# Two fp32r parts, two heads stacked in the array, and one maximum over two PSUM banks, in an attention kernel

## The chip, the cores and the metric

The kernel runs on one core of a Trainium2 chip. The metric is the device time of one execution in microseconds; lower is better. The core has TensorE (PE), VectorE (DVE), ScalarE (ACT), GpSimd (POOL) and SyncE (SP), which here issues all DMAs. The engines run their own instruction streams and meet at semaphores.

## The reference, cut to what matters

```python
xn = layernorm(x)                                  # x: (4, 2048, 256)
x = x + L0_attn(xn) + L0_ffn(xn)
xn = layernorm(x)
x = x + L1_attn(xn) + L1_ffn(xn)

# L0_attn: B, S, H, hd = 4, 2048, 16, 16
q, k, v = split(xn @ w_qkv.T)                      # per head 16 channels
q, k = rope(q), rope(k)
scores = einsum('bhqd,bhkd->bhqk', q, k) / sqrt(hd)
attn = softmax(scores, axis=-1)                    # over 2048 keys
out = einsum('bhqk,bhkd->bhqd', attn, v) @ w_out.T + b_out
```

L1_attn is a linear recurrence over the sequence, the two feed-forward parts are small dense layers. The change concerns L0_attn: 4 x 16 = 64 heads, each with 2048 x 2048 scores of depth 16, in float32.

## The kernel before, in words

There are three stages, parted by `end_phase`, where all engines meet.

**First dense stage** (`run_dense` over `SEG1`, 16 chunks of 512 tokens): normalisation, q, k and v, the rotation of q and k, and the first feed-forward part. The rotated q and k of 128 channels lie in `r_cos[j]`, j = 0 to 3. They are split into three bfloat16 parts: `split_hi` (ACT, L747), `remainder` (DVE, L977), `split_mid` (ACT, L752), `low` (POOL, L1201 to L1203). SP stores the parts to `scratch_q` and `scratch_k` (L373). On DVE, `remainder(0)` and `remainder(1)` stand ahead of the normalisation of the next chunk (`norm`), `remainder(2)` and `remainder(3)` behind it. POOL ends its chunk with `low(2)`, `low(3)` and the difference for the next chunk.

**Attention stage** (L583 to L657 on PE). A head's q and k come back as stacks of 96 rows: six products of parts (high x high, high x mid and so on), each 16 rows deep, so that one bfloat16 matmul of depth 96 gives a score in nearly float32. Every score is computed twice. `max_scores` (L587) computes a tile of 128 queries x 512 keys into one of four PSUM banks (banks 3 to 6), and `maxima` (DVE, L1011) reduces each bank to its row maximum. The maxima of a head, negated, split into two parts and transposed in four small DVE steps (`shift_rows`, L1016), are written by SP as two further rows of the q stack (`load_neg`, L398, 8 DMAs per head). Then `scores` (L596) computes the transposed scores, 128 keys x 512 queries with the shift inside, 98 rows deep, into one of three banks (0 to 2). `exponentials` (ACT, L798) turns them into `probs`, and `weigh` (L603) multiplies two tiles of `probs` with v in float32: 8 matmuls in four column strips of 32, all into bank 7.

The order is written out by hand in `head` (L640). A head has 16 tiles (kt). For each tile, PE issues `max_scores` and `scores` in turn for c = 0 to 3. The maxima run ahead: at slot kt of head j, PE works on tile kt + 4 of head j + 1, or at kt of 12 and above on tile kt - 12 of head j + 2. In odd tiles `weigh` for the pair before stands behind c = 1. Ahead of the loop 20 tiles of maxima run alone (L633), with two `merge_weights` between them; the last 20 tiles of scores have no maxima beside them. PE executes its instructions in order. `max_scores` c waits for `mx_free[c]`, so the four banks come free one by one. PE waits for the shift rows once per head, at its start (L641). SP's order per head is: store the output of the head before, the 8 shift rows, and at the head's end the 12 stack loads for the head three further.

**Last dense stage** (`SEG3`): output projection, the recurrence, the second feed-forward part, in fp32r matmuls (L532).

## Time and profile before

| | |
|---|---|
| median of 3 runs | 4193.63 us (4192.41 to 4196.5) |
| span of the profiled execution | 4191.7 us |
| PE busy | 3821.5 us (91%) |
| DVE busy | 3517.2 us (84%) |
| ACT busy | 2513.4 us (60%) |
| POOL busy | 773.6 us (18%) |
| first maxima matmul of attention starts | 522.3 us |
| last maxima matmul starts | 3339.7 us |
| last scores matmul starts | 3392.6 us |

The span is that of one profiled execution and times inside it count from its start. Busy time of PE is a union of matmul spans, which overlap in the pipeline: a share near 100% does not say that more could not be issued. What an engine waited for is written behind its group as idle time and releaser. The granted clock is a share of 2.4 GHz, so 1.00 is the high level and 0.50 the low one.

### The profile page before, as it was taken

Reading aid. Unit: us, or ns where it says so; the run is one execution under the profiler, and the core shown is the slowest. Engines: PE = TensorE matmul, PEld = TensorE weight load, DVE = VectorE, ACT = ScalarE, POOL = GpSimd, SP = SyncE. Lnnn points to the kernel's source line nnn. Section 1 sums busy time; section 2 is a strip of 40 time slices with the busy share of each in tenths; the row PEclk is TensorE's granted clock in tenths of the full one; section 3 lists DMA queues with packets and bytes.
Section 4 is the critical chain, followed back from the end, with each engine's and each line's share of the span. In section 5 each row is a group of like instructions: output and inputs, shape, how many; then the busy total and the mean of one; then the engine's idle time right before and its main releaser. Section 6 shows DMA issues by size and latency. Waiting matters only on the chain.

```text
span 4191.7 us, 65869 instructions
## 1 busy us (share of the span) xinstructions
PE 3821.5 (91%) x20944; PEld 1720.1 (41%) x20944; DVE 3517.2 (84%) x6409; ACT 2513.4 (60%) x4810; POOL 773.6 (18%) x480
## 2 busy tenths in 40 slices
PE   6777699999999999999999999999999968787775
PEld 4555423333333333333333333333333337666664
DVE  6777598888888888888888888888888728888886
ACT  2333247777777777777777777777777734333332
POOL 5666510000000000000000000000000015555655
PEclk9898879999999999999999999999999989998997
DMA  3222210000000000000000000000010021111100
GB/s 115 88 87 84 77 56 19 19 26 18 25 19 18 26 18 19 26 18 25 19 18 26 18 19 26 18 25 19 18 26 18 11 63 41 41 43 56 41 30 21
DMA packets 119548, 144.96 MB, mean 35 GB/s; under 512 B 32423, under 2 KB 93095, under 8 KB 119203
## 3 DMA queue, kind: packets, MB, share of 16 engines
q1 hardware_dynamic: 119459, 143.96, 11.5%
q8 instruction: 33, 0.54, 0.1%
q14 instruction: 56, 0.46, 0.0%
HBM read 91.96 MB, written 51.38 MB: 34 GB/s over the span
## 4 chain that ended last, share of the span: by engine, by line
PE 66%; issue 12%; POOL 10%; ACT 4%; POOLq 4%; DVE 3%; DVEq 1%; DMA 1%; SPq 0%; ACTq 0%
PE psum L615 23%; PE psum L593 21%; PE psum L600 20%; ACT probs L804 2%; POOL o L1286 2%; POOL r_cos L1199 2%; POOLq L1198 2%; PE psum L532 1%; POOL o_lo L1256 1%; POOL x_in L1206 1%; POOLq L1268 1%; POOLq L1270 1%; ACT o_head L724 1%; POOL a_raw L1246 1%; DVE o L1165 1%
## 5 line engine op out<-in xcount | busy, mean ns | idle before, releaser
L1013 DVE TENSOR_REDUCE max_part<-psum 128x1 f32<-128x512 f32 x4096 | 2512.5, 680 | 318.2 <-PE psum L593 318.2
L804 ACT ACTIVATE probs<-psum 128x512 f32<-128x512 f32 x4096 | 2069.4, 626 | 739.6 <-PE psum L600 739.6
L593 PE MATMUL psum<-k_stk,q_stk 96*128 96x512 bf16 x4096 | 1572.1, 384 | 26.5 <-DMA k_stk<-scratch_k 22.9
L600 PE MATMUL psum<-q_stk,k_stk 98*128 98x512 bf16 x4096 | 1554.7, 380 | 18.7 <-ACT probs L804 14.8
L615 PE MATMUL psum<-probs,v_head 128*32 128x512 f32 x8192 | 985.0, 598 | 1.1 <-ACT probs L804 1.1
L593 PEld LDWEIGHTS psum<-k_stk,q_stk 96*128 96x128 bf16 x4096 | 400.1, 98 | 849.5 <-issue 447.4
L600 PEld LDWEIGHTS psum<-q_stk,k_stk 98*128 98x128 bf16 x4096 | 395.7, 97 | 643.6 <-ACT probs L804 376.2
L1232 POOL COPY v_head<-v_all 128x256 f32 (+1 forms) x64 | 25.6, 402 | 2681.4 <-ACT o_head L724 2681.4
L615 PEld LDWEIGHTS psum<-probs,v_head 128*32 128x32 f32 x8192 | 213.8, 109 | 435.2 <-issue 434.8
L724 ACT ACTIVATE parts<-r_cos 128x512 bf16<-128x512 f32 x128 | 79.1, 630 | 322.8 <-POOL r_cos L1199 283.8
L506 PE MATMUL psum<-ident,xn 128*128 128x128 f32 x256 | 60.6, 412 | 164.6 <-DVE xn L937 164.3
L1286 POOL TENSOR_TENSOR o<-q,state 128x512 f32<-128x512 f32 x64 | 124.1, 1968 | 24.8 <-DVE state L1161 24.8
L513 PE MATMUL psum<-xn_t,w_qk 128*128 128x512 f32 x256 | 115.5, 604 | 6.0 <-DMA wf_v<-in_wf_v 6.0
L506 PEld LDWEIGHTS psum<-ident,xn 128*128 128x128 f32 x256 | 46.7, 212 | 175.0 <-DVE xn L937 125.9
L881 ACT ACTIVATE aw<-aw 128x32 f32<-128x32 f32 x16 | 3.7, 229 | 182.4 <-DVEq L1131 182.3
L724 ACT ACTIVATE o_hi<-o 128x2048 fp32r<-128x2048 f32 x16 | 30.6, 1913 | 131.9 <-DVE o L1165 131.9
L532 PE MATMUL psum<-w_hi_o,o_hi 128*128 128x256 f32 x256 | 74.4, 291 | 36.0 <-POOL o_lo L1256 20.3
L1165 DVE SCALAR_TENSOR_TENSOR o<-gate,o 128x2048 f32<-128x2048 f32 x16 | 66.6, 4165 | 38.2 <-POOL o L1286 38.2
L1197 POOL TENSOR_TENSOR r_sin<-r_sin,sin_t 128x512 f32<-128x512 f32 x64 | 82.2, 1285 | 82.3 <-DVE r_sin L975 82.3
L1203 POOL TENSOR_TENSOR parts<-r_cos,parts 128x512 bf16<-128x512 f32 x64 | 74.1, 1158 | 88.1 <-ACT parts L724 86.9
L1199 POOL TENSOR_TENSOR r_cos<-r_cos,r_sin 128x512 f32<-128x512 f32 x64 | 85.2, 1332 | 9.6 <-issue 0.9
L1256 POOL TENSOR_TENSOR o_lo<-o,o_hi 128x2048 fp32r<-128x2048 f32 x16 | 73.3, 4579 | 67.2 <-ACT o_hi L724 67.2
(145 smaller groups left out, 3690.9 us busy)
## 6 DMA issues: line engine op xcount, KB each, us to landing
q_stk<-scratch_q SPq DMA_DIRECT2D x384, 64.0 KB, 2.2
k_stk<-scratch_k SPq DMA_DIRECT2D x384, 64.0 KB, 2.2
scratch_q<-parts SPq DMA_DIRECT2D x32, 384.0 KB, 2.9
scratch_k<-parts SPq DMA_DIRECT2D x32, 384.0 KB, 3.0
scratch_o<-o_head SPq DMA_DIRECT2D x256, 34.0 KB
x_in<-in_x SPq DMA_DIRECT2D x16, 512.0 KB, 3.6
scratch_x<-x_in SPq DMA_DIRECT2D x16, 512.0 KB, 2.9
q_stk<-neg_t SPq DMA_DIRECT2D x512, 1.0 KB, 1.7
```

The lines of the kernel that those rows point to most:

```text
L513: last = mm(dst, weights[:, kt, cols], moving[:, kt, offset:offset + CH], start=(kt == 0), stop=(kt == n_k - 1))
L532: last = mm(dst, stationary(i, k).bitcast(F32R), moving(m, k).bitcast(F32R), start=(n == 0), stop=(n == len(pairs) - 1))
L593: mm(psum[:, NST + c, :], q_stk[j][0:ROWS, tile * P:(tile + 1) * P], k_stk[j][0:ROWS, c * 512:(c + 1) * 512], start=True, stop=True).then_ ...
L600: mm(psum[:, n % NST, :], k_stk[j % 3][0:ROWS + 2, kt * P:(kt + 1) * P], q_stk[j % 3][0:ROWS + 2, c * 512:(c + 1) * 512], start=True, stop ...
L615: last = mm(psum[32 * c:32 * c + 32, 7, :], v_head[j % 3][:, kt, :], probs[kt % NP][:, c * 512:(c + 1) * 512], start=(kt == 0), stop=(kt = ...
L724: return nc.scalar.activation(dst, src, ACT.Copy)
L804: nc.scalar.activation(probs[kt % NP][:, c * 512:(c + 1) * 512], psum[:, n % NST, :], ACT.Exp, scale=HD ** -0.5).then_inc(st_free[n % NST], 1)
L1013: v.tensor_reduce(max_part[g_off % 3][:, tile, c:c + 1], psum[:, NST + c, :], AX.X, ALU.max)\
L1165: v.scalar_tensor_tensor(o2[:, :, :].rearrange("p j t -> p (j t)"), gate2[:, :, :].rearrange("p j t -> p (j t)"), 1.0, o2[:, :, :].rearran ...
L1199: g_.tensor_tensor(r_cos[j][:, :], r_cos[j][:, :], r_sin[j][:, :], ALU.add).then_inc(rot_ready, 1)
L1256: g_.tensor_tensor(o2_lo[:, :, :].bitcast(F32R), o2[:, :, :], o2_hi[:, :, :], ALU.subtract).then_inc(o2_ready, 1)
L1286: last = g_.tensor_tensor(o2[:, j, :], q2[c % 2][:, j, :], state[c % 2][:, j, :], ALU.mult)
```

## The change

q and k are split into two fp32r parts (the high one rounded by ACT, the low one subtracted by POOL); `remainder` and `split_mid` go. A stack has 48 rows (three products) and 50 with the shift rows. Two heads lie in one stack, at rows 0 and 64, so that their matmuls use different halves of the array. A unit of work is now half of the queries of two heads instead of all queries of one; there are again 64 units of 16 tiles. A tile of maxima is two matmuls for each of two heads, in two neighbouring banks per head; DVE reduces both banks of a head in one instruction, half of the keys, with one semaphore pair per head instead of per bank. The order on PE changes: maxima of head 0, two scores, maxima of head 1, and the same again for the second bank of each head; `weigh` stands after the first half of an odd tile. The shift rows take 16 DMAs per unit, and their four small DVE steps are spread over two tiles. Stacks are double buffered by pair of heads; v is copied once per pair. The scratch tensors hold float32.

```diff
-NPARTS = 3
-ROWS = 6 * HD
+NPARTS = 2
+ROWS = 3 * HD
+NU = 64
...
-        NSTK, NP, NST = 3, 4, 3
-        q_stk = [sb(f"q_stk{j}", [P, S], BF16) for j in range(NSTK)]
-        k_stk = [sb(f"k_stk{j}", [P, S], BF16) for j in range(NSTK)]
-        v_head = [sb(f"v_head{j}", [P, KT, 2 * HD]) for j in range(NSTK)]
+        NSTK, NOUT, NP, NST = 2, 3, 4, 3
+        q_stk = [sb(f"q_stk{j}", [P, S]) for j in range(NSTK)]
+        k_stk = [sb(f"k_stk{j}", [P, S]) for j in range(NSTK)]
+        v_head = [sb(f"v_head{j}", [P, 2, KT, 2 * HD]) for j in range(NSTK)]
...
-        mx_full, mx_free = sems("mx_full", 4), sems("mx_free", 4)
+        mx_full, mx_free = sems("mx_full", 2), sems("mx_free", 2)
...
+        def max_head(c):
+            return c % 2
+        def max_chunk(s, c):
+            return 2 * (s % 2) + c // 2
+        def score_head(c):
+            return 1 - c % 2
...
+            def load_neg(turn, j):
+                sp.wait_ge(shift_stage, turn * (PERIOD * 4) + 4 * (j + 1))
+                q0 = query_column(j)
+                for head in range(2):
                     for half in range(2):
...
+                        for quad in range(4):
+                            base = 32 * quad + KT * half + KT // 2 * head
+                            sp.dma_start(dst[:, quad], neg_t[j % 3][base:base + KT // 2, :]).then_inc(neg_loaded[j % 3], 16)
...
+            def max_scores(turn, u, tile, c):
+
+                if u % 2 == 0 and tile == 0 and c == 0:
+                    pe.wait_ge(stk_loaded[buffer(u)], (turn * (PERIOD // 4) + (u // 4 + 1)) * (12 * 16))
+                head, bank = max_head(c), NST + 2 * max_head(c) + c // 2
+                if c // 2 == 0:
+                    pe.wait_ge(mx_free[head], turn * (PERIOD * KT) + (KT * u + tile + OPEN))
+                rows = slice(64 * head, 64 * head + ROWS)
+                q0, k0 = query_column(u) + tile // 2 * P, max_chunk(tile, c) * 512
+                last = mm(psum[:, bank, :], q_stk[buffer(u)][rows, q0:q0 + P].bitcast(F32R),
+                          k_stk[buffer(u)][rows, k0:k0 + 512].bitcast(F32R), start=True, stop=True)
+                if c // 2 == 1:
+                    last.then_inc(mx_full[head], 1)
...
+                    for half in range(2):
+                        if more:
+                            max_scores(turn, u, tile, 2 * half)
+                        scores(turn, j, kt, 2 * half)
+                        scores(turn, j, kt, 2 * half + 1)
+                        if more:
+                            max_scores(turn, u, tile, 2 * half + 1)
+                        if half == 0 and kt % 2:
                             if kt > 1:
                                 weigh(turn, j, kt // 2 - 1)
                             elif j > 0:
                                 weigh(turn, j - 1, KT // 2 - 1)
...
-                def split_mid(j):
-                    act.wait_ge(rem_ready, turn * (4 * NC) + (4 * c + j + 1))
-                    copy(parts[j][:, 1, :], r_cos[j][:, :]).then_inc(mid_ready, 1)
...
-                def remainder(j):
-                    dve.wait_ge(hi_ready, turn * (4 * NC) + (4 * c + j + 1))
-                    v.tensor_tensor(r_cos[j][:, :], r_cos[j][:, :], parts[j][:, 0, :], ALU.subtract).then_inc(rem_ready, 1)
...
+            def maxima(turn, u, tile, head):
+                dve.wait_ge(mx_full[head], turn * (PERIOD * KT) + (KT * u + tile + 1))
+                row, half = KT // 2 * head + tile // 2, tile % 2
+                bank = NST + 2 * head
+                v.tensor_reduce(max_part[u % 3][:, row, half:half + 1], psum[:, bank:bank + 2, :], AX.XY, ALU.max)\
+                    .then_inc(mx_free[head], 1)
...
+            def tile_maxima(turn, u, tile):
+                for head in range(2):
+                    maxima(turn, u, tile, head)
+                    if tile < 2 and u > 0:
+                        shift_rows(turn, u - 1, 2 * tile + head)
```

## Rows read from the trace of the kernel before

**Rows 1.** The page: busy tenths of PE in 40 slices, and the granted clock.
```profile
PE   6777699999999999999999999999999968787775
...
PEclk9898879999999999999999999999999989998997
```
**Rows 2.** Windows view of the loop: us, busy per engine (count), clock, DMA share, GB/s.
```profile
572.50:3340.40 2767.90, 2756.00 (x16049) 943.08 (x16049) 2469.82 (x4265) 2050.72 (x4077) 24.53 (x61) 1.00 0.08 21
```
**Rows 3.** Timeline, two tiles: start us, duration us, engine, line, operation, count.
```profile
2002.96 0.38 PE L600 MATMUL psum<-q_stk,k_stk 98*128 98x512 bf16 x1
2003.27 1.92 PE L615 MATMUL psum<-probs,v_head 128*32 128x512 f32 x16
...
2005.13 0.39 PE L593 MATMUL psum<-k_stk,q_stk 96*128 96x512 bf16 x1
...
2005.56 3.68 DVE L1013 TENSOR_REDUCE max_part<-psum 128x1 f32<-128x512 f32 x6 [0.58 <-PE psum L593]
...
2005.57 0.38 PE L593 MATMUL psum<-k_stk,q_stk 96*128 96x512 bf16 x1
...
2008.72 0.64 PE L615 MATMUL psum<-probs,v_head 128*32 128x512 f32 x4
```
**Rows 4.** Groups of the page: busy us, mean ns of one, idle before and its releaser.
```profile
L1013 DVE TENSOR_REDUCE max_part<-psum 128x1 f32<-128x512 f32 x4096 | 2512.5, 680 | 318.2 <-PE psum L593 318.2
L804 ACT ACTIVATE probs<-psum 128x512 f32<-128x512 f32 x4096 | 2069.4, 626 | 739.6 <-PE psum L600 739.6
```
**Rows 5.** Timeline, first 20 tiles: weight loads that DVE releases one by one.
```profile
549.39 0.11 PEld L593 LDWEIGHTS psum<-k_stk,q_stk 96*128 96x128 bf16 x1 [0.49 <-DVE max_part L1013]
...
549.99 0.11 PEld L593 LDWEIGHTS psum<-k_stk,q_stk 96*128 96x128 bf16 x1 [0.49 <-DVE max_part L1013]
```
**Rows 6.** Source view of L1023: duration in ns, min, median, max.
```profile
L1023 DVE TENSOR_REDUCE neg_max<-max_part x64: 206/209/219, 564.0 to 3341.3; 128x16 f32<-128x64 f32 x64
```
**Rows 7.** Timeline, last stage: fp32r matmuls of 512 columns, and of 256 after a pause.
```profile
3608.23 0.39 PE L532 MATMUL psum<-xn_hi,w_lo_k 128*128 128x512 f32 x1
3608.46 0.39 PE L532 MATMUL psum<-xn_hi,w_hi_k 128*128 128x512 f32 x1
...
3611.23 0.39 PE L532 MATMUL psum<-w_hi_out,a_hi 128*128 128x256 f32 x1 [0.51 <-POOL a_lo L1251]
3611.46 0.28 PE L532 MATMUL psum<-w_lo_out,a_hi 128*128 128x256 f32 x1
```
**Rows 8.** Windows view, 4 us each, columns as in rows 2.
```profile
526.00:530.00 4.00, 4.00 (x8) 0.73 (x7) 4.00 (x8) 0.00 (x0) 0.00 (x0) 0.50 0.50 140
...
3612.00:3616.00 4.00, 2.34 (x20) 2.14 (x18) 3.96 (x5) 1.91 (x1) 0.65 (x1) 1.00 0.00 0
3616.00:3620.00 4.00, 3.94 (x16) 2.48 (x17) 3.61 (x9) 0.85 (x2) 3.90 (x1) 0.67 0.00 0
```
**Rows 9.** Timeline at the low clock level, start of the loop.
```profile
573.73 0.63 PE L600 MATMUL psum<-q_stk,k_stk 98*128 98x512 bf16 x1
...
574.15 0.63 PE L593 MATMUL psum<-k_stk,q_stk 96*128 96x512 bf16 x1
...
574.82 0.69 DVE L1013 TENSOR_REDUCE max_part<-psum 128x1 f32<-128x512 f32 x1 [0.16 <-PE psum L593]
```
**Rows 10.** Timeline: the first shift rows, from the transpose to the first scores.
```profile
566.04 0.20 DVE L1031 STREAM_TRANSPOSE neg_t<-neg_hl 128x32 bf16<-128x32 bf16 x1
...
566.27 5.07 SPq L404 DMA_DIRECT2D q_stk<-neg_t  x8
...
572.49 0.58 PE L593 MATMUL psum<-k_stk,q_stk 96*128 96x512 bf16 x1 [0.83 <-DMA q_stk<-neg_t]
```
**Rows 11.** Timeline of one chunk of the first dense stage, its end.
```profile
258.05 0.63 ACT L724 ACTIVATE parts<-r_cos 128x512 bf16<-128x512 f32 x1 [2.73 <-DVE r_cos L979]
...
258.76 2.38 POOL L1203 TENSOR_TENSOR parts<-r_cos,parts 128x512 bf16<-128x512 f32 x2 [4.59 <-ACT parts L724]
```
**Rows 12.** Waits view, whole span: us in total, times, longest us.
```profile
POOL parts L1203 <- ACT parts L724: 86.9, 32, 4.6
```

More of the change, by code:

```diff
@@ L87, in build @@
         r_sin = [sb(f"r_sin{j}", [P, CH]) for j in range(4)]
-        parts = [sb(f"parts{j}", [P, NPARTS, CH], BF16) for j in range(4)]
+        parts = [sb(f"parts{j}", [P, NPARTS, CH]) for j in range(4)]
         r_gate = [sb(f"r_gate{i}", [P, 512]) for i in range(2)]
@@ L599, in scores @@
                 pe.wait_ge(st_free[n % NST], score_count(turn, n) + OPEN)
[L600 to L601 removed]
+                rows = slice(64 * score_head(c), 64 * score_head(c) + ROWS + 2)
+                q0 = query_column(j) + c // 2 * 512
+                mm(psum[:, n % NST, :], k_stk[buffer(j)][rows, kt * P:(kt + 1) * P].bitcast(F32R),
+                   q_stk[buffer(j)][rows, q0:q0 + 512].bitcast(F32R), start=True, stop=True).then_inc(st_full[n % NST], 1)
             def weigh(turn, j, pair):
@@ L638, in _, with unit @@
             pe.wait_ge(w12_free, 2)
-            def head(turn, j):
-                pe.wait_ge(neg_loaded[j % 3], (turn + j // 3) * 128 + 128)
+            def unit(turn, j):
+                pe.wait_ge(neg_loaded[j % 3], (turn * (PERIOD // 3) + (j // 3 + 1)) * (16 * 16))
                 for kt in range(KT):
-                    g_off, tile = max_tile(j, kt)
-                    for c in range(4):
-                        if exists(turn, g_off):
-                            max_scores(turn, g_off, tile, c)
-                        scores(turn, j, kt, c)
-                        if c == WEIGH_AT and kt % 2:
+                    u, tile = max_tile(j, kt)
+                    more = exists(turn, u)
+                    for half in range(2):
[6 more added lines that the diff above has]
+                        if half == 0 and kt % 2:
                             if kt > 1:
@@ L653, in head @@
                                 weigh(turn, j - 1, KT // 2 - 1)
-            run_heads(pe, head)
+            run_units(pe, unit)
             weigh(LOOP, 3, KT // 2 - 1)
@@ L832, in _ @@
             split_weight("ffn")
-            run_heads(act, head)
+            run_units(act, unit)
             copy_output(LOOP, 3)
@@ L1032, in shift_rows, with unit @@
                 last.then_inc(shift_stage, 1)
-            def tile_maxima(turn, g_off, tile):
-                for c in range(4):
-                    maxima(turn, g_off, tile, c)
-                    if tile == 0 and g_off > 0:
-                        shift_rows(turn, g_off - 1, c)
+            def tile_maxima(turn, u, tile):
+                for head in range(2):
+                    maxima(turn, u, tile, head)
+                    if tile < 2 and u > 0:
+                        shift_rows(turn, u - 1, 2 * tile + head)
             for tile in range(KT + AHEAD):
                 tile_maxima(0, tile // KT, tile % KT)
-            def head(turn, j):
+            def unit(turn, j):
                 for s in range(KT):
@@ L1052, in head @@
                                 shift_rows(turn, g_off - 1, stage)
-            run_heads(dve, head)
+            run_units(dve, unit)
             dve.wait_ge(tanh_alpha, 1)
@@ L1238, in _ @@
                                  ALU.subtract).then_inc(weights_split, 1)
-            run_heads(pool, head)
+            run_units(pool, unit)
             end_phase(pool, 2)
```

171 lines of the change are left out of this document (77 added, 94 removed).

## Prediction, made before the change was run

> **What bounds the kernel now.** I read the slices of the page first, to find the stages: the long flat stretch is attention, with PE at nine tenths and a full TensorE clock, between two dense stages [rows 1]. The windows view puts PE at 2756 of 2768 us there [rows 2], but matmul spans overlap, so the bound is read from start times, not from busy time. The timeline shows the pattern. Two tiles of 128 rows (one `weigh` in every two tiles) take 5.45 us, from the `weigh` at 2003.27 to the one at 2008.72 [rows 3]. The 16 matmuls of scores and of maxima start 0.218 us apart, which is 3.49 us. The `weigh` puts 2.17 us between the last score and the next matmul, 1.95 more than that spacing. The sum is 5.44 us, so PE's stream is full. DVE's reductions (680 ns each [rows 4], 0.60 apart where nothing holds them [rows 5]) need 8 x 0.60 = 4.8 us of the 5.45, and ACT 8 x 0.505 = 4.0 (2069.4 us over 4096 [rows 4]). DVE waited 318.2 us in 505 goes, all for L593 [rows 4]: that is the `weigh`, during which no maxima tile is filled. The other three of the four banks let DVE catch up. The loop holds 1004 tiles with maxima in 2768 us: 502 x 5.45 = 2736, and 62 head changes at about half a us each.
>
> **The reductions.** Eight of 512 elements per two tiles become four of 1024. The reduction of 64 elements takes 209 ns [rows 6], that of 512 takes 680, so 1.05 ns an element and 680 + 512 x 1.05 = 1.22 us for one of 1024. Back to back they would start 0.60 + 0.54 = 1.14 us apart, 4.56 us per two tiles instead of 4.8. A pattern over two banks is in no row; from 1.1 to 1.3 us covers it. So little is saved in DVE's own work, 0.24 us in 5.45.
>
> **The matmuls.** fp32r matmuls of 512 columns start 0.23 us apart, bf16 ones 0.218 [rows 7]. If two heads in different halves of the array run together, the 16 cost 8 x 0.23 = 1.84 us instead of 3.49; if not, 3.7. Row stacking is in no row; these are its two ends. The nearest row is the `weigh`: 16 records of 512 columns in four column strips fit in 1.92 us [rows 3], so strips do overlap. I take stacking as working. The Trainium skill (TensorEngine Tiling (Array Packing), Theoretical Speedup) gives up to 2x for two tiles of at most 64 rows; by it PE's need falls to 1.84 + 1.95 = 3.8 us in two tiles, without it it is 5.6. Neither figure sets the time below.
>
> **The waits, which set it.** PE's order in a tile becomes M0a, S0, S1, M1a, (`weigh` in odd tiles), M0b, S2, S3, M1b, where M is a matmul of maxima, 0 and 1 the head, a and b the two banks. M0a waits for DVE to have reduced head 0 of the previous tile, M1a for head 1. One semaphore now covers two banks, so there is one buffer per head where there were four independent banks. M0b stands behind M1a on PE. So DVE cannot begin tile k before M0b(k), M0b(k) cannot start before M1a(k), and M1a(k) waits for DVE's last reduction of tile k-1. The work of DVE and the refill by PE then follow each other, and in odd tiles the `weigh` lies inside the gap. Queued behind the waiting M1a are the `weigh`, M0b and both later scores, so ACT waits too.
> Even tile at full clock: two reductions, 1.14 + 1.22 = 2.36; M1a to M0b 0.2 (0 if they start together, 0.23 if one after the other); matmul start to reduction start 0.43 (2005.13 to 2005.56 [rows 3]); weights of an fp32r matmul not hidden after a pause 0.11 (0.39 against 0.28 for the next of the same shape [rows 7]). Sum 3.10 us.
> Odd tile: 2.36 + 0.23 + 1.95 + 0.43 + 0.11 = 5.08 us. Two tiles: 8.2 us instead of 5.45. No cover is left: DVE and PE wait for each other and ACT's 4.0 us fit easily.
> Doubling DVE's speed would not save it: with today's 512-element times, 2 x (0.60 + 0.68) + 3.5 = 6.1 us, still more than 5.45.
> The Trainium skill (TensorE: Matmul & The Clock Gate, Part 2) says that PE may pull weight loads ahead but that matmuls stay in program order; that is what keeps M0b behind M1a. It also (TensorEngine Tiling (Array Packing), Key Properties) has a change of tiling mode drain the array. The trace has this change already around every `weigh` and its cost is in the 1.95 us [rows 3].
>
> **The clock.** In the first 20 tiles, where DVE sets the pace and a matmul starts each 0.60 us, the granted clock is 0.50, PE's low level of 1.2 GHz [rows 8]. It also fell in dense work after a pause (3612 to 3620, granted 1.00 and then 0.67 [rows 8]). In the new pattern the even tiles are about as sparse as that first stretch (some 1.0 us of streaming in 3.1, beside 0.218 in 0.60), and the odd ones, with their `weigh`, are much denser. At the low level matmuls start 0.43 apart and a reduction starts 0.67 after its matmul [rows 9]; the `weigh` becomes 1.95 x 0.43/0.218 = 3.85. Even tile 2.36 + 0.43 + 0.67 + 0.11 = 3.57, odd 2.36 + 0.43 + 3.85 + 0.67 + 0.11 = 7.42: 11.0 us. Low activity in even tiles should lower the clock, the dense odd tiles raise it, so I take half of the time at each level: 9.6 us.
>
> **The shift rows.** Per unit 16 small DMAs instead of 8, on SP's queue, behind the store of the last output and before the stack loads. Eight take 5.07 us to issue and PE started 6.25 us after the transpose's end (566.24 to 572.49) [rows 10]. The last stage moves from tile 0 to tile 1 of the next unit but one, leaving two tiles of time. Sixteen: 0.2 + 6.25 + 5.07 = 11.5, then 0.25 to M1a: 11.75 us against two tiles. Each DMA has half as many pieces, so perhaps 0.5 us each instead of 0.63 (8 instead of 10.1 in all). I take the row. Stall per unit: 11.75 - 9.6 = 2.2 us (3.6 at full clock, 0.8 at low). The pair's stack loads (12 DMAs, 128 KB each) keep over twelve tiles of time; the v copies (32 instead of 64) run far ahead on POOL; the two small DVE steps between reductions add 0.2 us a unit, inside rounding.
>
> **Dense stages.** In the first, `remainder` (DVE) and `split_mid` (ACT) go. In a chunk, POOL's low part for j = 2 waited 4.59 us for ACT, which waited for DVE's remainder behind the normalisation [rows 11]. Those waits sum to 86.9 us [rows 12]. Two remainders also sat ahead of the normalisation. POOL's own 20 us a chunk remain. I take 3.5 us off each of 16 chunks, 55 us; bounds 0 and 87. The parts' stores grow from 384 to 512 KB and I take as hidden. The last stage keeps its work: 0.
>
> **Sum**, against the profiled 4191.7 us (the median is 2 us above). Unit 8 x 9.6 + 2.2 = 79.0; 1004 tiles are 62.75 units: 4957 against 2768, +2189. First 20 tiles: 20 x 3.57 + 5 for the merged weights + 4.5 for the shift rows = 81 against 50 (522.3 to 572.5), +31. Dense -55. Total 6357, given as 6350. The last 20 tiles, without maxima, stay.
>
> **Rivals.** (A) The clock stays high, as pauses between matmuls are about 1 us: unit 8 x 8.2 + 3.6 = 69.2, 4342, total 5742. For it: the clock was 1.00 over the loop [rows 2]; against it, the falls [rows 8]. (B) It stays low, as in the first 20 tiles: unit 8 x 11 + 0.8 = 88.8, 5572, total 6970. Against it: the `weigh` is nearly 4 us of dense work, which has raised it elsewhere. (C) On the other side: it works as meant. If DVE is never starved, two tiles take 4 x 1.14 = 4.56; the shift rows then stall 11.75 - 4.56 = 7.2 a unit; unit 43.7, 2742, total about 4110, faster. It decides where two tiles fall under 5.45 us, which needs M0b not to stand behind M1a, or refill hidden by a second buffer; the program has neither. (D) Stacking fails and pairs run one by one: M0b at +0.23 instead of +0.2 and the rest hidden under a reduction, so the low or mixed clock case hardly moves (under 30 us), and PE is denser, which favours A.
>
> **How the numbers follow.** Forecast (mixed clock, D in it) 0.53; A 0.23; B 0.15; C 0.05; 0.04 for a slower case outside. The range takes in A less the cheaper shift rows (5742 - 63 x 2.1 = 5610) and B: 5600 to 7000. Measurement tells 0.2% (8 us). Faster 0.05, same 0.01, slower 0.94.
>
> **What would show it.** Reductions of about 1.2 us, 2048 of them, busy 2.4 ms but idle more, waiting for the maxima matmuls; two tiles at 8 to 11 us; a 3 us gap in DVE around each `weigh`; PE waiting for DVE in 2000 places; a granted clock between 0.5 and 1 in attention; PE waiting for the shift rows at each unit. Wrong if DVE's gaps are under 0.3 us, or if reductions run over a `weigh`.

## The result, and the profile after

The changed kernel takes 6835.5 us (median of 4 runs, 6834.3 to 6836.8). The kernel before takes 4195.1 us beside it (median of 4, 4192.4 to 4198.4). The ratio is 1.629, with a 95% interval of 1.627 to 1.631. The time lies 8% above the forecast of 6350 and inside its range. The mechanism was the forecast one, and two of its terms were too small.

The page of the changed kernel: busy tenths and the granted clock in 40 slices [as in rows 1], then the groups that answer to rows 4.

```profile
PE   7876777777777777777777777777777777777776
...
DVE  7764444444444444444444444444444444438887
...
PEclk9985666666666666666666666666666666678988
...
L1036 DVE TENSOR_REDUCE max_part<-psum 128x1 f32<-128x1024 f32 x2048 | 2422.4, 1219 | 3024.0 <-PE psum L622 3024.0
L833 ACT ACTIVATE probs<-psum 128x512 f32<-128x512 f32 x4096 | 2214.0, 595 | 3205.6 <-PE psum L633 3205.4
L622 PE MATMUL psum<-k_stk,q_stk 48*128 48x512 f32 x4096 | 2085.2, 595 | 1287.3 <-DVE max_part L1036 985.8
L648 PE MATMUL psum<-probs,v_head 128*32 128x512 f32 x8192 | 1859.1, 1058 | 1.3 <-ACT probs L833 1.3
```

DVE's work hardly changed: 2422.4 us for 2048 reductions, where it was 2512.5 us for 4096 [rows 4]. Its idle time before them went from 318 to 3024 us, all of it waiting for the maxima matmuls. ACT's idle time grew by 2.5 ms, so both consumers starve. The clock row is at 5 or 6 tenths where it was at 9, and the windows view of the whole loop (columns as in rows 2) gives 0.66 for it:

```profile
604.50:5959.50 5355.00, 4126.92 (x16046) 1304.68 (x16048) 2385.68 (x2254) 2202.76 (x4076) 18.48 (x30) 0.66 0.08 11
```

The waits view of the changed kernel (us in total, times, longest us) has the other half of the circle:

```profile
DVE max_part L1036 <- PE psum L622: 3024.0, 1026, 28.2
PEld psum L622 <- DVE max_part L1036: 2032.9, 1915, 2.1
...
PE psum L622 <- DVE max_part L1036: 985.8, 1408, 1.4
...
PE psum L622 <- DMA q_stk<-neg_t: 271.7, 63, 8.2
```

DVE waits for PE once per tile (1026 times in 1024 tiles) and PE waits for DVE in nearly every tile and head. In the kernel before, the second of these waits hardly existed.

The timeline of two tiles shows the order of it. It answers to rows 3; two tiles run from the `weigh` at 3009.75 to the one at 3020.05.

```profile
3006.08 0.50 PE L622 MATMUL psum<-k_stk,q_stk 48*128 48x512 f32 x2 [0.39 <-DVE max_part L1036]
...
3006.62 2.36 DVE L1036 TENSOR_REDUCE max_part<-psum 128x1 f32<-128x1024 f32 x2 [0.60 <-PE psum L622]
...
3009.03 0.79 PE L622 MATMUL psum<-k_stk,q_stk 48*128 48x512 f32 x1
...
3009.75 3.64 PE L648 MATMUL psum<-probs,v_head 128*32 128x512 f32 x16
...
3013.32 0.61 PE L622 MATMUL psum<-k_stk,q_stk 48*128 48x512 f32 x1
...
3013.32 0.84 PE L633 MATMUL psum<-q_stk,k_stk 50*128 50x512 f32 x2
...
3013.97 2.35 DVE L1036 TENSOR_REDUCE max_part<-psum 128x1 f32<-128x1024 f32 x2 [5.00 <-PE psum L622]
...
3016.92 2.35 DVE L1036 TENSOR_REDUCE max_part<-psum 128x1 f32<-128x1024 f32 x2 [0.60 <-PE psum L622]
...
3020.05 1.08 PE L648 MATMUL psum<-probs,v_head 128*32 128x512 f32 x4
```

DVE ends the tile at 3008.98 (3006.62 + 2.36). M1a has gone out at 3009.03; then PE runs the whole `weigh`, 3.57 us, before M0b can start at 3013.32. DVE resumes at 3013.97, 5.00 us after it stopped. The even tile costs 2.36 + 0.60 = 2.96 us and the odd one 2.35 + 5.00 = 7.35, together 10.3 us where two tiles took 5.45. The maxima matmul and the scores of the other head at 3013.32 start in the same instant, so the stacking works as written; it saves time that nothing was waiting for.

Where the extra 2642.8 us of the profiled span lie, by the first and last starts of the matmuls of maxima and of scores in the two traces (in the kernel before, the last maxima matmul starts at 3339.9; the 3339.7 given above is the start of its weight load):

| stretch | before | after | difference | forecast |
|---|---|---|---|---|
| up to the first maxima matmul | 522.3 | 529.5 | +7.2 | -55 |
| first 20 tiles | 50.2 | 75.0 | +24.8 | +31 |
| loop with maxima | 2767.4 | 5355.0 | +2587.6 | +2189 |
| last 20 tiles of scores | 52.7 | 72.1 | +19.4 | 0 |
| last dense stage | 799.1 | 802.9 | +3.8 | 0 |

### The profile page after: what moved, and what is told of

It reads as the page before. It is cut to its first block, busy times and chain, and to the rows that moved or that the text cites. A ratio compares the mean times of both kernels' runs of the same rounds, so it can differ in the third digit from the quotient of the medians.

```text
span 6834.5 us, 62973 instructions
## 1 busy us (share of the span) xinstructions
PE 5210.4 (76%) x20944; PEld 2099.6 (31%) x20944; DVE 3437.3 (50%) x4297; ACT 2632.6 (39%) x4746; POOL 771.2 (11%) x448
## 3 DMA queue, kind: packets, MB, share of 16 engines
q1 hardware_dynamic: 98944, 152.85, 10.5%
## 4 chain that ended last, share of the span: by engine, by line
PE 47%; DVE 23%; issue 13%; SPq 9%; POOL 4%; DMA 2%; POOLq 1%; DVEq 0%; ACT 0%; ACTq 0%
PE psum L648 23%; DVE max_part L1036 17%; PE psum L622 17%; SPq L428 9%; PE psum L633 4%; DMA q_stk<-neg_t 2%; POOL o L1313 1%; PE psum L549 1%; POOL o_lo L1283 1%; PE psum L558 1%; DVE r_sin L1004 1%; DVE x_mix L986 1%; DVE nt L948 1%; DVE nt L950 1%; POOLq L1295 1%
## 5 line engine op out<-in xcount | busy, mean ns | idle before, releaser
L1036 DVE TENSOR_REDUCE max_part<-psum 128x1 f32<-128x1024 f32 x2048 | 2422.4, 1219 | 3024.0 <-PE psum L622 3024.0
L833 ACT ACTIVATE probs<-psum 128x512 f32<-128x512 f32 x4096 | 2214.0, 595 | 3205.6 <-PE psum L633 3205.4
L622 PE MATMUL psum<-k_stk,q_stk 48*128 48x512 f32 x4096 | 2085.2, 595 | 1287.3 <-DVE max_part L1036 985.8
L648 PE MATMUL psum<-probs,v_head 128*32 128x512 f32 x8192 | 1859.1, 1058 | 1.3 <-ACT probs L833 1.3
L622 PEld LDWEIGHTS psum<-k_stk,q_stk 48*128 48x128 f32 x4096 | 805.8, 230 | 3217.1 <-DVE max_part L1036 2032.9
L633 PE MATMUL psum<-q_stk,k_stk 50*128 50x512 f32 x4096 | 1688.3, 536 | 6.7 <-ACT probs L833 5.5
L633 PEld LDWEIGHTS psum<-q_stk,k_stk 50*128 50x128 f32 x4096 | 705.2, 234 | 75.2 <-ACT probs L833 59.2
L648 PEld LDWEIGHTS psum<-probs,v_head 128*32 128x32 f32 x8192 | 303.8, 158 | 895.8 <-issue 892.1
L1184 DVE TENSOR_TENSOR_SCAN state<-decay,state,v 128x512 f32<-128x512 f32 x48 | 82.3, 1774 | 0.0
L549 PE MATMUL psum<-wf_v,k_act 128*128 128x256 f32 x256 | 81.6, 489 | 0.0
```

What stands on the lines that cost most here:

```text
L549: last = mm(dst[:, i * D:(i + 1) * D], stationary[:, kt, t0:t0 + P], weights[:, kt, :], start=(kt == 0), stop=(kt == n_k - 1))
L622: last = mm(psum[:, bank, :], q_stk[buffer(u)][rows, q0:q0 + P].bitcast(F32R), k_stk[buffer(u)][rows, k0:k0 + 512].bitcast(F32R), start=Tr ...
L633: mm(psum[:, n % NST, :], k_stk[buffer(j)][rows, kt * P:(kt + 1) * P].bitcast(F32R), q_stk[buffer(j)][rows, q0:q0 + 512].bitcast(F32R), st ...
L648: last = mm(psum[32 * c:32 * c + 32, 7, :], v_head[buffer(j)][:, score_head(c), kt, :], probs[kt % NP][:, c * 512:(c + 1) * 512], start=(k ...
L833: nc.scalar.activation(probs[kt % NP][:, c * 512:(c + 1) * 512], psum[:, n % NST, :], ACT.Exp, scale=HD ** -0.5).then_inc(st_free[n % NST], 1)
L1036: v.tensor_reduce(max_part[u % 3][:, row, half:half + 1], psum[:, bank:bank + 2, :], AX.XY, ALU.max)\
```

## The experiments

The theory T was that two things set the time: the hand-over (one buffer per head, M0b behind M1a on PE, and the `weigh` between them), and the low clock that comes with its pattern, which stretches the `weigh`. The rivals were that DVE's two-bank reductions are slow as such, that PE's own work (fp32r, stacking) is the load, and that the 16 shift-row DMAs carry more than was thought. Up to and with the run on the first dense stage, each time below is that of one execution; four executions of the changed kernel lie within 2.6 us of each other.

### The place of the weigh

```diff
-                        if half == 0 and kt % 2:
+                        if half == 1 and kt % 2:
```

> Edit: the changed kernel with the weigh moved from between the two half tiles to the end of the odd tile, behind M1b. In the changed kernel two tiles take 10.30 us (3009.75 to 3020.05), and DVE stands idle 5.0 us of them around the weigh and 0.6 us in the even tile. Theory (hand-over: M0b stands behind M1a on PE, and the weigh lies in that gap): DVE's long gap falls from 5.0 to about 1 us, since the weigh now runs beside two reductions of 1.22 us. If the clock is granted high, two tiles take about 6.3 us and the kernel about 5000 us; if it stays mixed, 8 to 9.8 us and up to 6500. The even gap of 0.6 us stays, since the order M1a, M0b stays. Rival 1 (the lower clock alone makes the kernel slow, PE being the bound): the place of the weigh changes nothing, two tiles stay at 10.3 us, 6830 us. Rival 2 (a reduction over two banks is what is dear): no change either.

It took 5763.6 us, 1072 less than the changed kernel, with not one instruction more or less. DVE's idle time fell from 3024 to 1948 us. The `weigh` now lies behind M1b and overlaps a reduction. It is not fully hidden: at the low clock it still lasts 3.5 us and DVE has 2.36 us of work, so behind one `weigh` DVE waits 2.29 us (the reductions at 2508.21), where some 1 us was expected. The windows view shows the clock in a stretch of the loop, here at 0.70 instead of 0.66, well short of 1.00:

```profile
1000.00:3000.00 2000.00, 1659.24 (x7481) 571.11 (x7473) 1111.91 (x1052) 1004.32 (x1898) 9.21 (x15) 0.70 0.10 15
```

### The order of the heads

Both maxima of head 0 are issued before both of head 1, and the `weigh` stays between the halves. M0b then no longer stands behind M1a.

```diff
         def max_head(c):
-            return c % 2
+            return c // 2
         def max_chunk(s, c):
-            return 2 * (s % 2) + c // 2
+            return 2 * (s % 2) + c % 2
         def score_head(c):
-            return 1 - c % 2
+            return 1 - c // 2
```

> Edit: the changed kernel with the order M0a, S0, M0b, S1, (weigh), M1a, S2, M1b, S3, so that both banks of a head are filled before the other head's turn; the scores' heads are exchanged so that stacked pairs remain pairs. The weigh stays between the half tiles. Theory (hand-over): PE can refill head 0 while DVE reduces head 1, so the gap in even tiles (0.6 us) goes; in odd tiles the weigh hides behind head 0's reduction in part. Two tiles about 5.5 us at the high clock, kernel about 4700 us; about 7.7 us at the low clock, 5600. The shift rows' 12 us then stall each unit by 5 to 7 us. Rival 1 (clock alone): two tiles stay near 10.3 us, as the same work is streamed. Rival 2 (two-bank reductions): no change, 6830 us.

It took 5333.0 us. This is the largest single effect of an edit to the order: 1502 us. DVE's timeline has what changed:

```profile
2505.05 2.36 DVE L1034 TENSOR_REDUCE max_part<-psum 128x1 f32<-128x1024 f32 x2 [7.60 <-PE psum L622]
2507.59 1.23 DVE L1034 TENSOR_REDUCE max_part<-psum 128x1 f32<-128x1024 f32 x1 [0.18 <-PE psum L622]
2512.31 4.62 DVE L1034 TENSOR_REDUCE max_part<-psum 128x1 f32<-128x1024 f32 x4 [3.50 <-PE psum L622]
```

The even gap is 0.18 us or nothing (four reductions in 4.62 us, back to back), instead of 0.60. The odd gap is 3.50 us at the low clock, since head 1 is refilled only behind the `weigh`. The wait for the shift rows rose from 272 to 449 us, as two tiles now leave them less time, and the 7.60 us gap is one of these.

With the order of the heads and the late `weigh` together (the edits of both runs above):

> Edit: both moves, the order by heads and the weigh at the end of the odd tile. Theory (hand-over): DVE is hardly starved, two tiles 4.6 to 5.0 us at the high clock, unit about 48 us with the shift rows' stall of about 7, kernel about 4500 us; at the low clock PE's 7.3 us for two tiles are the bound, 5400. Rival 1 (clock alone): 10.3 us, 6830 us. Rival 2: no change.

5309.1 us, practically the same as with the order alone. So the two edits don't add up: with the order by heads, the late `weigh` brings nothing more. The refill behind the `weigh` has not gone either: DVE waits for the maxima matmuls for 1516 us in all, against 1544 in the run before. With it stay the low clock (0.80 over the span) and the shift rows (290 us of waiting).

### Four independent banks again

The change is kept whole except that each bank has its own semaphore pair and its own reduction of 512.

```diff
-        mx_full, mx_free = sems("mx_full", 2), sems("mx_free", 2)
+        mx_full, mx_free = sems("mx_full", 4), sems("mx_free", 4)
...
-                if c // 2 == 0:
-                    pe.wait_ge(mx_free[head], turn * (PERIOD * KT) + (KT * u + tile + OPEN))
+                pe.wait_ge(mx_free[c], turn * (PERIOD * KT) + (KT * u + tile + OPEN))
```

> Edit: the changed kernel with one reduction of 512 elements and one semaphore pair per bank, as before the change; order, stacking and fp32r parts stay. Theory (hand-over through one buffer per head): four banks again let DVE lag behind PE by up to four reductions, so the weigh is hidden; two tiles about 5.1 us at the high clock (DVE 8 x 0.60 = 4.8), kernel about 4500 us; at the low clock PE is the bound with 8 x 0.43 + 3.85 = 7.3 us, 5400. Rival 1 (clock alone): 10.3 us for two tiles, 6830 us. Rival 2 (the reductions over two banks are the cause): DVE gaps vanish too, so this run does not tell it from the theory by its time; the two runs with moved instructions do.

5066.9 us, though DVE has 93 us more work. In a stretch at full clock it shows the two tiles of the kernel before, 2504.64 to 2510.09, that is 5.45 us:

```profile
2504.64 1.92 PE L646 MATMUL psum<-probs,v_head 128*32 128x512 f32 x16
2510.09 1.92 PE L646 MATMUL psum<-probs,v_head 128*32 128x512 f32 x16
```

So stacking and fp32r alone gain nothing either: with four banks DVE's eight reductions (4.88 us) plus a gap of 0.58 behind the `weigh` set the pace. Of the 870 us that this version still loses against the kernel before, 835 lie in the loop, where PE waits 484 us for the shift rows in 63 goes and the clock is 0.84. The two hang together. PE stands idle for the shift rows until 2487.0; behind that the windows have 0.59 for 8 us, and 1.00 from 2503 on:

```profile
2487.00:2495.00 8.00, 7.73 (x36) 3.24 (x36) 4.43 (x8) 3.77 (x8) 0.00 (x0) 0.59 0.00 0
2503.00:2519.00 16.00, 15.23 (x96) 6.18 (x95) 14.26 (x24) 11.71 (x25) 0.00 (x0) 1.00 0.01 3
```

So this wait cost PE more than its own length, as the matmuls behind it ran at the low level. No run says how the 835 us divide between the two, and the clock also falls at times with no such wait near.

### Half the reduction

Each reduction reads only the second bank of its head, so half of the maxima are left out; everything else, the semaphores too, is as in the changed kernel.

```diff
-                v.tensor_reduce(max_part[u % 3][:, row, half:half + 1], psum[:, bank:bank + 2, :], AX.XY, ALU.max)\
+                v.tensor_reduce(max_part[u % 3][:, row, half:half + 1], psum[:, bank + 1, :], AX.X, ALU.max)\
```

> Edit: the changed kernel where each reduction reads only the second of its two banks, 512 elements instead of 1024 (half of the keys are left out of the row maxima); both banks are still filled and waited for. Theory (hand-over): only DVE's own part of the chain shrinks, four times 0.54 us in two tiles, 10.3 to about 8.2 us; the gaps of 0.6 and 5.0 us stay, and the kernel takes about 5800 us, still far above the kernel before. Rival 1 (the clock alone): 10.3 us, 6830 us. Rival 2 (DVE's reductions are the bound): two tiles fall in proportion to DVE's work, to about 5.2 us, kernel near 4100 us.

5569.6 us. Halving DVE's work took away 1058 us of it and left it 2814 us of idle time:

```profile
2504.05 1.37 DVE L1036 TENSOR_REDUCE max_part<-psum 128x1 f32<-128x512 f32 x2 [0.60 <-PE psum L622]
2508.29 1.29 DVE L1036 TENSOR_REDUCE max_part<-psum 128x1 f32<-128x512 f32 x2 [2.87 <-PE psum L622]
2510.18 1.37 DVE L1036 TENSOR_REDUCE max_part<-psum 128x1 f32<-128x512 f32 x2 [0.60 <-PE psum L622]
```

The gaps are the same 0.60 us and, at full clock, 2.87; two tiles take 1.89 + 4.24 = 6.13 us (the prediction's 6.1), more than the 5.45 of before. The speed of the reduction isn't the cause. Part of what the run gained is the clock, 0.75 over the loop where the changed kernel has 0.66.

### Only the two-bank reduction, on the kernel before

bf16, four banks, the old stacks; only one reduction and one semaphore pair per two banks.

```diff
-                pe.wait_ge(mx_free[c], turn * (3 * KT) + (KT * g_off + tile + OPEN))
+                if c % 2 == 0:
+                    pe.wait_ge(mx_free[c // 2], turn * (3 * KT) + (KT * g_off + tile + OPEN))
```

> Edit: the kernel before with one part of the change alone, one reduction per two banks and one semaphore pair per two banks (bfloat16 parts, one head, order and weigh as before; all four shift steps in tile 0). The order on PE is by bank, so the first pair can be refilled while DVE reduces the second. Theory (hand-over): the loss is small but there, since M0 waits for a reduction of 1.22 us that started late and the weigh starves DVE longer; worked out instruction by instruction two tiles take 6.1 to 6.4 us instead of 5.45, kernel 4500 to 4700 us; the clock stays 1.00. Rival 1 (the clock, by way of the 48-row matmuls): no change, 4195 us. Rival 2 (reductions over two banks are the cause): most of the loss appears here, 6000 us and more.

4499.1 us, 7% over the kernel before, at a clock of 1.00. The timeline has two tiles at 6.10 us:

```profile
2502.61 1.92 PE L618 MATMUL psum<-probs,v_head 128*32 128x512 f32 x16
2508.71 1.92 PE L618 MATMUL psum<-probs,v_head 128*32 128x512 f32 x16
...
2505.33 4.62 DVE L1016 TENSOR_REDUCE max_part<-psum 128x1 f32<-128x1024 f32 x4 [1.49 <-PE psum L594]
```

DVE's four reductions are 0.26 us shorter than the eight of the run with four banks (4.62 for 4.88), and the gap is 0.91 us longer (1.49 for 0.58 [rows 3]). Two buffers where there were four is a loss by itself even with the order of the kernel before and the full clock.

This run also limits what can be said of the clock. Two tiles take 6.10 us here at 1.00, and 6.13 in the run with half the reduction, whose clock is 0.75 over the loop. So the length of the pattern alone doesn't decide the level. The matmuls differ too (96 rows of bfloat16 one by one, 48 rows of fp32r in pairs), and so do the waits for the shift rows; no run parts these, and it stays open which of them lets the clock fall.

### The clock

Scores are repeated (the same matmul into the same bank, 3 and 5 times) behind M0a and behind M1b, in the gaps where PE waits.

```diff
-                        scores(turn, j, kt, 2 * half + 1)
-                        if more:
-                            max_scores(turn, u, tile, 2 * half + 1)
+                        if half == 0:
+                            scores(turn, j, kt, 1, 3)
+                            if more:
+                                max_scores(turn, u, tile, 1)
+                        else:
+                            if more:
+                                max_scores(turn, u, tile, 3)
+                            scores(turn, j, kt, 3, 5)
```

> Edit: the changed kernel where PE repeats two scores matmuls of every tile into the same bank in the places where it would wait: S1 three times ahead of M1a, S3 five times behind M1b. Nothing of the hand-over changes. It prices the clock: in the changed kernel the weigh takes 3.64 us, as it runs at 0.50 each time, and the even tile runs at 1.00. Theory (hand-over plus a clock that falls in the sparse tiles): the denser stream keeps the clock at 1.00, the weigh takes 1.95 us, two tiles about 8.2 to 8.6 us, kernel about 5800 us; the gaps in DVE remain 0.6 and about 3 us. Rival 1 (the clock alone makes the kernel slow): two tiles fall to near PE's work at the high clock, under 6 us. Another outcome: the clock stays low, then the added work costs time, 11 us and more.

6363.0 us: 6144 more matmuls and 472 us less. The clock didn't hold throughout (0.85 over the loop), so the expected 5800 was missed; around a wait for the shift rows that ends at 2491.58, for one, it is between 0.50 and 0.75 for some 20 us. But stretches of both kinds stand side by side, and where it is at 1.00 the trace has the hand-over by itself (the repeats don't hold up M1a, which starts at 2526.65 where DVE ended at 2526.59). From the windows and the timeline:

```profile
2518.89:2543.41 24.52, 23.53 (x133) 12.08 (x132) 14.13 (x12) 14.34 (x25) 0.00 (x0) 1.00 0.00 1
```
```profile
2518.89 1.92 PE L650 MATMUL psum<-probs,v_head 128*32 128x512 f32 x16
2527.07 1.92 PE L650 MATMUL psum<-probs,v_head 128*32 128x512 f32 x16
```

Two tiles take 8.17 us there, in each of three pairs in that stretch; the prediction had 8.2 for this case. At the low level the `weigh` is 3.64 us long. In the changed kernel the split is: 5.45 before, 8.17 by the hand-over alone (+2.7), 10.3 with the clock (+2.1). How the clock does it is seen in short windows of the changed kernel:

```profile
3007.00:3013.50 6.50, 5.76 (x23) 1.55 (x24) 1.97 (x2) 2.01 (x4) 0.00 (x0) 0.50 0.07 22
3013.50:3017.00 3.50, 2.03 (x12) 1.02 (x12) 2.44 (x3) 2.17 (x4) 0.00 (x0) 0.99 0.00 0
```

It rises just behind each `weigh` (0.50 up to 3013.5) and falls again at 3017.0, when the scores of the even tile have gone out. So it has the period of the pattern: the high level comes when the dense `weigh` is over, and is gone before the next one. The Trainium skill (TensorE: Matmul & The Clock Gate, A second HAM failure mode: psum-queue depth-cycling) describes a kernel whose PE idles briefly between groups of matmuls while it cycles through PSUM banks, and whose clock swings between the two levels; this trace agrees, with 0.50 and 0.99 in turn and PE gaps of up to 1.08 us in the even tile.

### The shift rows

Both parts of a head's shift lie side by side in the transposed tile, so that one DMA carries two rows: 8 per unit instead of 16, with the same bytes.

```diff
-                    for half in range(2):
-                        row = 64 * head + ROWS + half
-                        dst = q_stk[buffer(j)][row:row + 1, q0:q0 + S // 2].rearrange("p (t q i) -> p q t i", q=4, i=32)
+                    row = 64 * head + ROWS
+                    dst = q_stk[buffer(j)][row:row + 2, q0:q0 + S // 2].rearrange("p (t q i) -> p q t i", q=4, i=32)
```

> Edit: the changed kernel with the shift rows in 8 DMAs of two rows instead of 16 of one, by another order of the columns of the split maxima. In the changed kernel 16 DMAs issue in 10.9 us and PE starts 12.05 us after the transpose's start of the queue; a unit lasts 85.4 us, 3.0 above eight times 10.3. Theory (issue time per DMA): the issue falls to 5.5 us, PE no longer waits, a unit lasts about 82.5 us and the kernel about 6650 us. Rival (the price is per piece moved, not per DMA): nothing changes, 6830 us.

6622.1 us, 213 less, or 3.4 us for each of the 63 units, and PE's wait for `neg_t` is gone from the list. One issue takes 0.61 us with two rows and 0.64 with one (medians of 512 and of 1024), so the price goes by the DMA. In the changed kernel the unit's boundary reads:

```profile
3067.64 0.20 DVE L1054 STREAM_TRANSPOSE neg_t<-neg_hl 128x32 f32<-128x32 f32 x1
...
3067.87 10.90 SPq L428 DMA_DIRECT2D q_stk<-neg_t  x16
...
3079.92 0.79 PE L622 MATMUL psum<-k_stk,q_stk 48*128 48x512 f32 x1 [4.16 <-DMA q_stk<-neg_t]
```

Sixteen issues take 10.9 us, 0.68 each on the average, though each has half as many pieces as before, when one took 0.63 [rows 10]. PE goes on 12.3 us after the transpose's start (3067.64 to 3079.92), and the step had 11.5.

### The first dense stage

The prediction gave 55 us to this stage and it gained nothing. In the kernel before, DVE's normalisation began at 246.68; here it begins 3.5 us earlier, as predicted. It ends at the same time, as the start of its last step shows, first in the kernel before and then in the changed one:

```profile
256.04 1.38 DVE L937 TENSOR_SCALAR xn<-x_in,mv,nt 128x256 f32<-128x256 f32 x4
```
```profile
255.96 1.38 DVE L966 TENSOR_SCALAR xn<-x_in,mv,nt 128x256 f32<-128x256 f32 x4
```

The timeline of DVE in the changed kernel, then that of POOL:

```profile
243.14 1.39 DVE L959 BATCH_NORM_STATS2 stats<-x_in 128x6 f32<-128x256 f32 x4
...
248.95 1.15 DVE L948 TENSOR_TENSOR nt<-nt 128x4 f32<-128x4 f32 x1
250.17 1.15 DVE L950 TENSOR_TENSOR nt<-nt 128x4 f32<-128x4 f32 x1
...
255.24 0.16 DVE L948 TENSOR_TENSOR nt<-nt 128x4 f32<-128x4 f32 x1
```
```profile
248.81 1.27 POOL L1226 TENSOR_TENSOR parts<-r_cos,parts 128x512 fp32r<-128x512 f32 x1
250.04 1.26 POOL L1220 TENSOR_TENSOR r_sin<-r_sin,sin_t 128x512 f32<-128x512 f32 x1
...
252.66 2.48 POOL L1226 TENSOR_TENSOR parts<-r_cos,parts 128x512 fp32r<-128x512 f32 x2
260.19 1.89 POOL L1209 TENSOR_TENSOR x_dif<-xn_t 128x1024 f32<-128x1024 f32 x1 [5.04 <-ACTq L777]
```

A step on 4 elements takes 0.16 us once POOL is still (255.24) and 1.15 us beside it. The long ones end with the POOL operation: DVE's at 250.10 and 251.32, POOL's at 250.08 and 251.30. They advance by one or two per POOL operation, so the normalisation is done only when POOL is, whenever it began; POOL's own wait moved from the parts (86.9 us [rows 12]) to `x_dif` (92.0 us in 16 goes). The Trainium skill (SBUF — State Buffer, SBUF: two separate sides) has DVE and GpSimd share a pair of ports as an exclusive lock, held for a whole instruction; the trace agrees, with the ends 0.02 us apart.

If this is what holds the chunk, only less work on POOL shortens it. The test: POOL's `low(2)` and `low(3)` go to DVE.

```diff
                 if there(segment, c + 1):
                     norm(turn, c + 1)
+                dve.wait_ge(hi_ready, turn * (4 * NC) + (4 * c + 4))
+                for j in (2, 3):
+                    v.tensor_tensor(parts[j][:, 1, :].bitcast(F32R), r_cos[j][:, :], parts[j][:, 0, :],
+                                    ALU.subtract).then_inc(lo_ready, 1)
```

> Edit: the changed kernel where, in the first dense stage, the low parts for j = 2 and 3 are made by DVE behind the normalisation instead of by POOL. In the changed kernel a chunk still takes 30.64 us although DVE lost two subtractions ahead of the normalisation: it began 3.5 us earlier but its steps on 4 elements took 1.15 to 1.27 us each while POOL's operations ran, and 0.16 us once POOL was idle, and it ended where it did before. Theory (small DVE steps are held while a POOL operation runs, so the normalisation ends with POOL's last): with 2.5 us less POOL work the normalisation ends about 2.5 us earlier, chunk about 28.2 us, kernel 30 to 40 us less, 6795 us. Rival (PE or ACT set the chunk): no change of the chunk.

6796.5 us, 39 less. The source view of the `x_dif` line gives the chunk's period as (438.9 - 16.9)/15 = 28.13 us, against (475.1 - 17.1)/15 = 30.53 in the changed kernel: 2.40 us less, where the two operations took 2.48 (252.66 above). The period is read from 15 intervals.

```profile
L1213 POOL TENSOR_TENSOR x_dif<-xn_t x16: 1893/1894/1896, 16.9 to 438.9; 128x1024 f32<-128x1024 f32 x16
```
```profile
L1209 POOL TENSOR_TENSOR x_dif<-xn_t x16: 1892/1893/1894, 17.1 to 475.1; 128x1024 f32<-128x1024 f32 x16
```

### Versions meant to beat the kernel before

Three versions keep the parts of the change that work and shorten the hand-over. All have the eight DMAs, a `weigh` after every tile (8 matmuls instead of 16 after every second), and maxima 8 tiles ahead instead of 4. The first adds that to the four banks:

```diff
-        AHEAD = 4
+        AHEAD = 8
...
-                        if half == 0 and kt % 2:
-                            if kt > 1:
-                                weigh(turn, j, kt // 2 - 1)
+                        if half == 1:
+                            if kt > 1:
+                                weigh(turn, j, kt - 2)
```

(The `weigh` stands behind half 1, the tile's end, in all three.)

> Edit: a version meant to be fast: the changed kernel with four independent banks (reductions of 512), the weigh split into one tile at the end of every tile instead of two tiles in every odd one, the shift rows in 8 DMAs, and the maxima 8 tiles ahead instead of 4, so that the shift rows have six tiles. Theory (hand-over, clock, shift rows): DVE's 8 x 0.61 = 4.9 us are the bound of two tiles if the clock is granted high, unit about 39.5 us against 44.1 before, kernel about 3950 us; with the clock low PE needs 7.4 us for two tiles, unit 60, kernel 5200 us; alternating, between them. Rival: the 0.6 us gap per two tiles of the kernel before returns in another place, 5.45 us, kernel 4200.

4189.9 us (10 runs), ratio 0.9985 with an interval of 0.9975 to 0.9994: about even. The clock is 0.99 over the loop, and two tiles take 5.3 us, where 4.9 us and a kernel of 3950 were expected at the high clock. DVE hardly waits any more (140 us in the whole run), but its reductions are 0.65 us apart, not 0.61, and PE waits for ACT ahead of a scores matmul 1013 times, 277 us in all; that ACT is the limit now wasn't tested.

The second repeats one score in each half tile, to keep the clock up:

> Edit: the version with four banks and the split weigh, and in it every scores matmul S1 and S3 done twice into the same bank. PE then streams about 4.8 us of two tiles' 4.9. Theory (the clock falls for sparse streams of 48-row matmuls): the clock is granted at 1.00 throughout, two tiles 4.9 to 5.1 us, kernel 3950 to 4050 us, and faster than the same without repeats if that one's clock is below 1.00. If the clock was high anyway, the repeats cost 0 to 0.2 us per two tiles, up to 100 us.

4403.3 us, ratio 1.050 (1.048 to 1.052). This expectation was wrong: the clock in the loop was already at 0.99 without the repeats, so they only lengthened PE's stream, from 2.65 to 2.9 us a tile. That case was in the expectation, but with a cost of up to 100 us; it was 213.

The third has the two-bank reductions, the order by heads, and the `weigh` at the tile's end:

> Edit: the changed kernel with its one reduction per two banks, the order by heads, the split weigh at the end of every tile, the shift rows in 8 DMAs and the maxima 8 tiles ahead. Theory: DVE's own need is 4.56 us for two tiles, less than the 4.9 of four banks, but PE refills a head only after its reduction ends, and about 1 us of weigh stands ahead of that refill: some 0.3 us of gap per tile, two tiles about 5.1 us at the high clock, kernel about 4050 us; 7.4 us and 5200 at the low clock. If two-bank reductions pay once the hand-over is hidden, this one is the fastest of the three.

4163.6 us, ratio 0.992 (0.990 to 0.994), the fastest of all, though by under 1%. Expected was about 4050. Its timeline:

```profile
2507.24 2.36 DVE L1034 TENSOR_REDUCE max_part<-psum 128x1 f32<-128x1024 f32 x2
2508.10 1.06 PE L646 MATMUL psum<-probs,v_head 128*32 128x512 f32 x8
2509.86 2.36 DVE L1034 TENSOR_REDUCE max_part<-psum 128x1 f32<-128x1024 f32 x2 [0.26 <-PE psum L621]
```

A tile takes 2.62 us, DVE's 2.36 and a gap of 0.26, so the gap in an odd tile is no longer 5.00 us. The loop is 100 us shorter than before (599.1 to 3266.1, against 572.5 to 3339.9), some 10 us of it because it has four tiles less. The stretches around it give most of that back: the last 24 tiles of scores take 94 us (3266.1 to 3360.1) where the last 20 took 53, and the first 24 tiles of maxima, with nothing beside them, 67 us (531.8 to 599.1) where the first 20 took 50.

## Why the prediction was right, and where it was wrong

**The bound and the reductions** held: the reduction takes 1.219 us against 1.22, two of them 2.36.

**The waits** held as a mechanism. The forecast even tile (3.10 us at full clock) is 2.96: its gap is 0.60 where the step had 0.74. The forecast two tiles at full clock (8.2) are 8.17 in the run with repeated scores. That the order on PE and the single buffer cause it is shown by three runs from different sides: another place of the `weigh` (-1072 us), another order of heads (-1502), four banks (-1769); halving the reduction kept the gaps. In all three the clock rose as well (0.70, 0.80 and 0.84 over the loop, for 0.66), so these differences are not the price of the hand-over alone; that price, 2.7 us in two tiles, is read in stretches at one level. The Trainium skill's rule that the prediction cites from TensorE: Matmul & The Clock Gate, that matmuls keep program order, is seen at 3009.75: M0b stays behind the `weigh` though its bank has been free since DVE reduced that head, at about 3007.8.

**The clock** was the right mechanism with a mis-sized term. The step averaged the two levels over time, 9.6 us for two tiles. But the clock isn't independent of the pattern: the odd tile with its `weigh` always gets the low level (7.42 forecast, 7.35 measured) and the even one mostly the high (3.10 and 2.96). Put together from the prediction's own numbers, that is 10.5; measured is 10.3. The missing 0.7 us in 502 pairs of tiles are 351 of the 399 us by which the loop exceeds its forecast.

**The shift rows**: 2.2 us a unit forecast, measured 85.3 - 8 x 10.3 = 2.9, since 16 issues cost 10.9 us (0.68 each instead of 0.63). PE's waiting, 4.3 us a unit, isn't all loss. That is the other 47 us of the loop. Eight DMAs gave back 3.4 us a unit, so the price per DMA, not per piece, is right.

**The first 20 tiles** took 25 us more and not 31.

**The dense stage** is the step that failed. It forecast -55 us by taking POOL's wait for the parts as time to be gained. The wait went, and the chunk stayed at 30.5 us: what ended it was a normalisation that can't finish beside POOL. The next thing late should have been looked for: in the kernel before, too, the small DVE steps were 1.03 to 1.26 us long beside POOL and 0.16 after it.

**The last 20 tiles** were put at 0 and took 19 us more. The work there is as before, but the granted clock is 0.71, where the kernel before had 1.00 (changed kernel, then the kernel before):

```profile
5962.00:6030.00 68.00, 62.67 (x226) 18.18 (x230) 7.91 (x13) 38.67 (x77) 0.00 (x0) 0.71 0.06 18
```
```profile
3341.00:3392.00 51.00, 44.21 (x237) 10.78 (x236) 8.06 (x13) 39.88 (x80) 0.00 (x0) 1.00 0.07 24
```

The rise of 7 us ahead of the first maxima matmul lies behind the last chunk (the last `x_dif` starts at 474.9 and 475.1). It wasn't tested; larger parts to store and load are the likely cause.

Rival B, the clock that stays low (6970), lies nearer to the measured 6835 than the forecast (6350) does. Its mechanism isn't what happened, as the trace has both levels by turns; but the block that makes the time, the odd tile, did run as B had it. "Works as meant" (4110) needed M0b not to stand behind M1a; the version that does this, with fewer DMAs and a split `weigh`, ends at 4164.

## What to carry to other kernels

Merging two semaphores and two buffers into one saves instructions, but it halves the depth of the queue between two engines: write down who refills what behind which instruction before counting the saving, and keep long blocks such as a `weigh` out of the stretch between a release and its refill. Sum a clock effect tile by tile, by which block runs at which level; an average over time misses that the long block can always be the one at the low level. And when a wait is to be removed, find what would be late next: an engine that proceeds only between another's instructions is not freed by an earlier start.

## What the hardware showed that was not expected

- The granted clock locked to the kernel's own pattern of 10.3 us, 0.50 for about 6.5 us and 0.99 for 3.5, over nearly all of the loop (the median `weigh` matmul is 1061 ns long, the longest 1062 and the shortest 589).
- In the tail of scores and weighing alone the clock was 0.71 with 50-row fp32r matmuls and 1.00 with 98-row bf16 ones, though the work per tile is the same in count and columns. No run separates rows from type, or from the later cadence that follows.
- DVE steps on 4 elements took 1.15 us instead of 0.16 beside POOL operations of 1.27 us, and ended with them.
- A shift-row DMA of 1 KB took SP 0.68 us to issue, longer than one of the kernel before with twice the pieces (0.63). Putting the same bytes into 8 of them removed PE's wait.
- Behind a wait of PE for the shift rows, with four banks, the granted clock was 0.59 for 8 us and 1.00 again from 16 us behind it.
- Two matmuls of different halves of the array started in the same instant (3013.32), and at the low level the weight load of a 48-row fp32r matmul took 0.28 us where a 96-row bf16 one took 0.11 [rows 5].
